# First attention: one whole shift product per head, turned products ahead of the next scores, and one low difference earlier on DVE

### Which function is being tuned?

```python
q = q * cos + rotate_half(q) * sin + fenc
k = k * cos + rotate_half(k) * sin + fenc
dots = jnp.einsum('bhid,bhjd->bhij', q, k) * scale
attn = jax.nn.softmax(dots, axis=-1)
out = jnp.einsum('bhij,bhjd->bhid', attn, v)
out = out.transpose(0, 2, 1, 3).reshape(b, n, INNER)
return out @ w_out.T + b_out
```

### Which lines change?

`shift` was done in two calls for each unit, each with two products that use 64 of the 128 rows, one for each head, on different halves of the rows; the next unit's scores stood between the calls. Now it is one call with one product of all 128 rows and 512 columns for each head, `start=True`, and the semaphore between the halves is gone. The turned products follow right behind, and the scores of unit u + 2 come after them. On DVE the low difference of the last step's unit 3 now precedes the cosine product of the projected q.

```diff
--- before.py
+++ after.py
@@ -458,7 +458,6 @@
         v_split = s.sem("v_split")
         scores_ready = s.sem("scores_ready")
         max_ready = s.sem("max_ready")
-        shift_begun = s.sem("shift_begun")
         turned_ready = s.sem("turned_ready")
         exp_ready = s.sem("exp_ready")
         pt_hi_ready = s.sem("pt_hi_ready")
@@ -580,29 +579,21 @@
                                           w_hi[:, a, V, :], w_lo[:, a, V, :])
                 done.then_inc(proj_ready["v"], 1)
 
-            def shift(g, u, own):
+            def shift(g, u):
 
                 n = 4 * g.number + u
-                if own:
-                    pe.wait_ge(shift_begun, n + 1)
-                else:
-                    if n == 0:
-                        pe.wait_ge(prep.four_k_ready, 1)
-                    if n == 1:
-                        pe.wait_ge(prep.xt_ready, BLOCKS)
-                        pe.wait_ge(prep.alpha_taken, 1)
-                    pe.wait_ge(max_ready, n + 1)
-                    if not (g.first() and u < 2):
-                        pe.wait_ge(pt_split, n - 1)
-                half = P // 2
+                if n == 0:
+                    pe.wait_ge(prep.four_k_ready, 1)
+                if n == 1:
+                    pe.wait_ge(prep.xt_ready, BLOCKS)
+                    pe.wait_ge(prep.alpha_taken, 1)
+                pe.wait_ge(max_ready, n + 1)
+                if not (g.first() and u < 2):
+                    pe.wait_ge(pt_split, n - 1)
                 for h in range(HQ):
-                    r = h if own else 1 - h
-                    rows = slice(r * half, (r + 1) * half)
-                    done = pe.matmul(turned[:, u % 2, h, :, rows], neg_max[rows, u, h:h + 1].to_broadcast([half, P]),
-                                     unit[rows, rows].unsqueeze(1).to_broadcast([half, TPB, half]), start=not own,
-                                     stop=False, skip_group_check=True)
-                if not own:
-                    done.then_inc(shift_begun, 1)
+                    pe.matmul(turned[:, u % 2, h, :, :], neg_max[:, u, h:h + 1].to_broadcast([P, P]),
+                              unit[:].unsqueeze(1).to_broadcast([P, TPB, P]), start=True, stop=False,
+                              skip_group_check=True)
 
             def turned_score(g, u):
                 par = g.par()
@@ -635,13 +626,11 @@
             def by_heads(g, u):
 
                 if g.there():
-                    shift(g, u, False)
+                    shift(g, u)
+                    turned_score(g, u)
                 to = g if u < 2 else g.ahead(1)
                 if to.there():
                     score(to, (u + 2) % 4)
-                if g.there():
-                    shift(g, u, True)
-                    turned_score(g, u)
 
             def values(g, u):
                 par = g.par()
@@ -948,10 +937,10 @@
             def step(g):
                 last, nxt, later = g.ahead(-1), g.ahead(1), g.ahead(2)
                 for u, slot in enumerate(("q", "k")):
+                    if u == 0 and last.there():
+                        probs_lo(last, 3)
                     if later.there():
                         times_cos(later, u, slot)
-                    if u == 0 and last.there():
-                        probs_lo(last, 3)
                     if u == 1 and g.there():
                         probs_lo(g, 0)
                     if g.there():
```

### What does the profiler show before the change?

How to read it: one execution, slowest core, us unless ns; L and a number is a source line. 1 busy time by engine, 2 the same in 40 slices (tenths; PEclk the granted TensorE clock), 3 DMA queues, 4 the chain that set the end, 5 groups by cost and what they waited for, 6 DMA issues and landing times. The chain is left out here.

```text
span 1213.6 us, 46999 instructions
## 1 busy us (share of the span) xinstructions
PE 1077.0 (89%) x19757; PEld 804.0 (66%) x19757; DVE 1031.2 (85%) x1690; ACT 932.7 (77%) x1283; POOL 799.6 (66%) x699
## 2 busy tenths in 40 slices
PE   1379999999999999999999999999967889989788
PEld 0256777777777777777777777777745756666567
DVE  5589999999999999999999999999858588888673
ACT  2579999989989899899898998989824466666454
POOL 3758988888888888888888888888324112212131
PEclk9889999999999999999999999999979899999989
DMA  6011211112112111111111211211000011111001
GB/s 234 18 36 41 49 39 46 46 38 52 40 41 52 37 48 44 39 49 42 46 46 38 50 42 40 53 37 46 12 3 4 24 37 46 30 32 49 4 18 53
DMA packets 38712, 51.63 MB, mean 43 GB/s; under 512 B 12326, under 2 KB 19656, under 8 KB 38248
## 3 DMA queue, kind: packets, MB, share of 16 engines
q1 hardware_dynamic: 35528, 44.70, 14.1%
q10 hardware_dynamic: 2976, 3.94, 1.0%
HBM read 6.64 MB, written 2.10 MB: 7 GB/s over the span
## 5 line engine op out<-in xcount | busy, mean ns | idle before, releaser
L927 DVE TENSOR_TENSOR ah_pt_lo<-ah_turned,ah_pt_hi 128x1024 f16<-128x1024 f32 x256 | 312.2, 1220 | 37.6 <-ACT ah_pt_hi L745 37.5
L920 DVE TENSOR_REDUCE ah_neg_max<-ah_scores 128x2 bf16<-128x1024 f32 x256 | 310.9, 1214 | 0.0
L738 ACT ACTIVATE ah_turned<-ah_turned 128x1024 f32<-128x1024 f32 x256 | 261.1, 1020 | 25.4 <-PE ah_turned L617 25.4
L745 ACT ACTIVATE ah_pt_hi<-ah_turned 128x1024 f16<-128x1024 f32 x256 | 262.2, 1024 | 8.2
L659 PE MATMUL ah_pv<-ah_v_hi,ah_pt_hi 128*128 128x65 f16 x2048 | 213.9, 195 | 1.2 <-DVE ah_heads_out L935 1.0
L660 PE MATMUL ah_pv<-ah_v_lo,ah_pt_hi 128*128 128x64 f16 x2048 | 212.0, 192 | 0.0
L661 PE MATMUL ah_pv<-ah_v_hi,ah_pt_lo 128*128 128x65 f16 x2048 | 210.9, 193 | 0.0
L659 PEld LDWEIGHTS ah_pv<-ah_v_hi,ah_pt_hi 128*128 128x128 f16 x2048 | 184.7, 97 | 21.7 <-issue 1.3
L528 POOL TENSOR_TENSOR ah_sin_part<-ah_sin_part,aw_sin 128x512 f32<-128x512 f32 x126 | 160.0, 1270 | 54.7 <-DMA ah_sin_part<-ah_qk_full 54.2
L660 PEld LDWEIGHTS ah_pv<-ah_v_lo,ah_pt_hi 128*128 128x128 f16 x2048 | 187.6, 98 | 0.7
L661 PEld LDWEIGHTS ah_pv<-ah_v_hi,ah_pt_lo 128*128 128x128 f16 x2048 | 187.7, 97 | 0.0
(11 more groups left out here) (251 smaller groups left out, 2487.3 us busy)
## 6 DMA issues: line engine op xcount, KB each, us to landing
ah_sin_part<-ah_qk_full SPq DMA_DIRECT2D x512, 64.0 KB, 2.1
b_k_stack<-b_k_hi SPq DMA_DIRECT2D x64, 32.0 KB, 1.9
out_x<-m_x_all SPq DMA_DIRECT2D x8, 256.0 KB, 2.0
m_x_all<-in_x ACTq DMA_DIRECT2D x1, 1792.0 KB, 9.0
b_q_stack<-b_q_hi ACTq DMA_DIRECT2D x56, 32.0 KB, 2.0
p_w_raw<-in_w_a SPq DMA_DIRECT2D x1, 1344.0 KB, 11.2
b_k_stack<-b_k_lo SPq DMA_DIRECT2D x32, 32.0 KB, 2.1
b_q_stack<-b_q_lo SPq DMA_DIRECT2D x32, 32.0 KB, 2.0
```

The source lines that it names most:

```text
L738: act.activation(turned[:, u % 2, :, :, :], turned[:, u % 2, :, :, :], ACT.Exp).then_inc(exp_ready, 1)
L745: act.activation(pt_hi[:, u, :, :, :], turned[:, u % 2, :, :, :], ACT.Copy).then_inc(pt_hi_ready, 1)
L920: dve.tensor_reduce(neg_max[:, u, :], scores[:], AX.X, ALU.max, negate=True).then_inc(max_ready, 1)
L927: dve.tensor_tensor(pt_lo[:, u, :, :, :], turned[:, u % 2, :, :, :], pt_hi[:, u, :, :, :], ALU.subtract).then_inc(pt_split, 1)
```

### How long did it take before?

| | before |
|---|---|
| time, median of 3 runs | 1216.61 us (1215.86 to 1218.3) |
| the profiled execution's own time | 1215.4 us |
| span of its profile | 1213.6 us |
| PE busy (TensorE products) | 1077.0 us, 89% |
| DVE busy | 1031.2 us, 85% |
| ACT busy (ScalarE) | 932.7 us, 77% |
| POOL busy (GpSimd) | 799.6 us, 66% |
| mean granted TensorE clock | 0.979 |

### Faster or slower?

Change in run time: +1.4%.

| | before | after |
|---|---|---|
| time, median | 1216.23 us (1215.41 to 1218.3) | 1233.53 us (1232.74 to 1234.24) |
| ratio, 95% interval | | 1.0145 (1.0132 to 1.0157) |
| span of the profile | 1213.6 us | 1231.6 us |
| one step of the first attention | 12.73 us | 13.01 us |

The account below looks back on a forecast made before the run. No single engine was taken as full; engines hand work round. A copy 0.83 us later, less 0.36 us given back, leaves 0.47 us per step; 62 full steps make 29 us, so 1246 us, range 1222 to 1262.

Parts of the forecast that it names:

- The releaser: ScalarE's copy of the projected q: it starts 0.08 us after DVE's cosine product ends, so that product was taken to release it.
- The late copy: ScalarE's copy of the projected q: forecast to start at 565.30 instead of 564.47, 0.83 us later in each step.
- the wait that is filled: DVE's 0.30 us wait for the projection before a step's first cosine product, to be filled by the moved low difference.
- What ScalarE gives back: ScalarE's 0.36 us wait for the turned products, the only one forecast to give back some delay, leaving 0.47 us per step.
- a larger cost, hidden: TensorE's whole shift products: estimated 0.48 us against 0.24, 0.24 us more per unit, 1.0 us per step; nothing added.
- The way to a faster time that the prediction named: ScalarE catches up before its probabilities are wanted, DVE's 0.30 us is saved: about 1198 us; chance of faster 0.18.

### Why was the prediction right, and where its sum was too large?

**The main cause.** The kernel became 17.3 us slower (1216.23 to 1233.53 us) because DVE now takes a low difference of 1.2 us ahead of the cosine product, and ScalarE's copy of the same projected q may not start until that product is done. The copy stands ahead of the step's exponentials in ScalarE's list, so these, and with them the low differences for which DVE waits later in the step, all move back, and so does the next cosine product. Undoing this move alone brought the kernel to 1205.4 us; making it alone on the kernel before brought it to 1262.7 us, with a step of 13.47 us instead of 12.73; and letting the copy go ahead of the cosine product, with the move kept, gave 1205.4 us as well. The last of these shows the link itself and not only the instruction: the low difference no longer lengthens the step once the copy does not stand behind it; TensorE then sets the step, at 12.6 us.

**The releaser was read rightly against the profile's own label.** The profile put the copy's wait down to TensorE's projection before the change. The prediction took the cosine product as the releaser, since the copy started 0.08 us after that product ended and the code waits for both. In the kernel that lets the copy go ahead of the product, the copy did start 0.04 us after the projection, so it was the product that had held it back.

**The late copy: 0.83 us forecast, 0.73 us measured.** The prediction took the wait that is filled off the low difference, and the stretch on DVE up to the cosine product did grow only by the rest, from 3.47 to 4.20 us. The prediction let the low difference start where DVE's last instruction ended, at 563.40. After the change the low difference starts 0.34 us after the start of the instruction before it, which takes 0.42 us: neighbours on an engine overlap by some 0.08 us. The prediction counted this overlap behind the low difference and not ahead of it.

**What ScalarE gives back: 0.36 us forecast, 0.46 us measured.** The wait for the turned products of unit 2 went, as forecast, because they no longer stand behind scores that have to wait for the next maximum. But a wait of 0.36 us in the profile runs from the end of the instruction before it, and ScalarE would have started the next one before that end: the copy of the projected v and the exponential behind it lay 0.95 us apart before (569.92, 570.87), and lie 0.48 us apart after, where nothing waits (568.68, 569.16). The mechanism was right in both terms. Their sizes were each 0.1 us off, both towards a slower time, so that 0.47 us a step became 0.27, and 29 us became 17.

**TensorE: a larger cost, hidden.** The prediction estimated 0.24 us more for a unit's shift and added nothing for it. Measured, a unit's two whole products take 0.53 us against 0.23 us for the two pairs of halves, so 0.30 us more, 1.2 us in a step. Adding nothing was right in this kernel: TensorE needs 12.61 us a step, as the kernel shows in which it is 100% busy, and the changed kernel's step is 13.01 us. TensorE is the next limit, and it is why the kernel without the DVE move stops at 1205.4 us. The Trainium skill, "TensorE: Matmul & The Clock Gate", Part 3 on packing small matmuls, says that small matmuls placed on different parts of the array can run concurrently. The trace agrees: two half products of 256 columns, each on its own 64 rows, are done in 0.12 us, while a single product of 512 columns in the q projection takes 0.22 us from its start to the next one's, and the two whole shift products run one behind the other.

**The two parts of the change pull in opposite directions.** The part on TensorE (whole products, turned products first) is worth 9.9 us without the DVE move (1215.4 to 1205.4 us) and 29 to 30 us with it (1262.7 to 1233.5 us; 47.3 less 17.3 us against the before of each). How its gain splits between the new order and the larger products was not tried.

**The way to a faster time that the prediction named did not come.** It was that ScalarE catches up and DVE's 0.30 us wait is saved, for 1198 us. The wait was saved, and of the 0.55 us wait ahead of unit 2's low difference only 0.11 us was left (569.96 + 1.21 to 571.28), but DVE then waits 0.37 us for probabilities ahead of unit 0's low difference and 0.38 us for the projected k. ScalarE did not catch up: from the late copy to the end of unit 2's probabilities it had 8.00 us of work without a marked wait.

**Busy shares would have misled.** In the middle of the first attention TensorE rose from 96.7% to 98.9% busy while the kernel slowed, which looks like a full TensorE. The Trainium skill, "Perfetto Trace Analysis", "Identifying the Most-Contended Engine", warns that the matmul busy share is no good measure of how close a kernel is to TensorE's roofline. The runs here agree: at 98.9%, with modelled ends, a step was still 0.40 us, or 3%, longer than TensorE needs.

### What carries over to other kernels?

Before moving an instruction forward to fill a short wait, ask who waits for the instruction that it overtakes, and follow that engine's list to where it comes back: here filling a wait of 0.3 us lengthened a loop over two engines by 0.7 us. Where two engines read the same buffer one after the other, try letting the one with spare time at that point go first: here that alone took back the whole cost of the order on the other (1233.5 to 1205.4 us). When waits and durations are added up, use distances from start to start in a stretch where nothing waits; here idle times read from printed ends came out about 0.1 us too short.

### What did the runs show of the hardware that was not expected?

ScalarE and DVE start an instruction before the printed end of the one before it: a copy of 128x512 on ScalarE prints 0.59 us, and the next instruction starts 0.48 us after it; a low difference on DVE prints 1.22 us and the next one starts after 1.14 us. Two shift products of 512 columns took 0.53 us and not the 0.48 us estimated from the rate of the half products.
